# A recurrence of 8,192 steps on VectorE and ScalarE, cut into two chains of 512 channels

**Profile.** One profiled execution on the slowest core, in us unless ns is written; L12 is line 12 of the kernel. 1 busy time (PEld: TensorE's weight loads), 2 busy tenths in 40 slices (PEclk: granted clock), 3 DMA queues, 4 the chain that ended last, 5 costly groups with the idle time before them and its releaser, 6 DMA issues.

```text
span 3710.9 us, 50201 instructions; the slowest of 8 cores (3691.3 to 3710.9 us)
## 1 busy us (share of the span) xinstructions
PE 2080.1 (56%) x10180; PEld 1172.8 (32%) x10180; DVE 2441.8 (66%) x12121; ACT 1923.0 (52%) x10497; POOL 62.5 (2%) x161
## 2 busy tenths in 40 slices
PE   3776355555545555555555656555555566665532
PEld 2554233333323333323333333333233333332210
DVE  5776666666666666665566666666666666666655
ACT  4886445555555555545554555555555444555543
POOL 1000000000000000000000000000000000000000
PEclk7776677777676777777767777777778887777765
DMA  6664144333343333333333444343443444433321
GB/s 179 206 199 137 58 113 120 111 105 108 104 108 99 103 111 102 113 95 119 99 120 115 144 128 127 123 134 117 134 139 123 139 131 135 132 116 122 120 64 60
DMA packets 280239, 446.41 MB, mean 120 GB/s; under 512 B 31872, under 2 KB 162944, under 8 KB 275840
## 3 DMA queue, kind: packets, MB, share of 16 engines
q1 hardware_dynamic: 278496, 441.08, 39.5%
q0 software_dynamic: 1440, 2.12, 0.4%
HBM read 386.44 MB, written 58.73 MB: 120 GB/s over the span
## 4 chain that ended last, share of the span: by engine, by line
DVE 54%; ACT 34%; issue 9%; PE 1%; DMA 1%; POOL 0%; DVEq 0%; ACTq 0%; SPq 0%; POOLq 0%
DVE pk L638 42%; ACT d L752 34%; DVE pk L653 8%; DVE xnm L495 1%; DVE xnq L460 1%; DMA raw<-w 0%; PE pk L899 0%; PE pk L896 0%; DMA b_d<-b 0%; ACT d L772 0%; DVE pk L542 0%; PE pk L858 0%; ACT stage L762 0%; DVE mvm L488 0%; DMA s_d<-stage 0%
## 5 line engine op out<-in xcount | busy, mean ns | idle before, releaser
L638 DVE TENSOR_TENSOR_SCAN pk<-atab,d 128x16 f32<-128x16 f32 x8191 | 1639.1, 200 | 1230.2 <-ACT d L752 1067.8
L752 ACT ACTIVATE d<-pk 128x8 f32<-128x8 f32 x8192 | 1465.4, 179 | 1739.8 <-DVE pk L638 1578.3
L913 PE MATMUL pk<-xfT,w1r 128*128 128x256 bf16 x4096 | 716.9, 334 | 1067.5 <-ACT h_odd L789 589.1
L913 PEld LDWEIGHTS pk<-xfT,w1r 128*128 128x128 bf16 x4096 | 445.5, 116 | 1387.0 <-issue 1259.3
L653 DVE TENSOR_SCALAR pk<-pk,al,b_sb 128x128 f32<-128x128 f32 x1024 | 408.0, 398 | 0.0
L884 PE MATMUL pk<-xsT,wb_sb 128*128 128x256 bf16 x1984 | 356.6, 342 | 0.0
L931 PE MATMUL pk<-w2r,h_odd 128*128 128x512 bf16 x1024 | 323.0, 457 | 30.4 <-DVE qb L575 15.2
L884 PEld LDWEIGHTS pk<-xsT,wb_sb 128*128 128x128 bf16 x1984 | 242.1, 122 | 80.1 <-issue 8.2
L772 ACT ACTIVATE d<-pk 128x128 f32<-128x128 f32 x496 | 188.2, 379 | 0.0
L881 PE MATMUL pk<-sel,bBt 128*128 128x256 bf16 x248 | 84.5, 341 | 172.2 <-ACT d L772 150.6
L931 PE MATMUL pk<-w2r,raw 128*128 128x512 bf16 x512 | 173.7, 484 | 0.2 <-DMA w2r<-s_d 0.2
(11 more groups left out here) (86 smaller groups left out, 1405.0 us busy)
## 6 DMA issues: line engine op xcount, KB each, us to landing
w1r<-s_d SPq DMA_DIRECT2D x512, 256.0 KB, 3.2
w2r<-s_d SPq DMA_DIRECT2D x1024, 128.0 KB, 3.1
raw<-w SPq DMA_DIRECT2D x32, 1024.0 KB, 6.7
xq<-xp SPq DMA_DIRECT2D x32, 512.0 KB, 4.6
xw<-xm SPq DMA_DIRECT2D x32, 512.0 KB, 4.8
s_d<-stage SPq DMA_DIRECT2D x64, 256.0 KB, 6.5
q_d<-qb SPq DMA_DIRECT2D x64, 256.0 KB, 2.1
raw<-xm SPq DMA_DIRECT2D x32, 512.0 KB, 4.4
```

What stands on the lines that cost most here:

```text
L638: i = vector.tensor_tensor_scan(out=u_ps[t % 8], data0=(amtab if t == HALF else atab), data1=d1[:, 16 * sl:16 * sl + 16], initial=0.0, op0 ...
L752: i = scalar.activation(out=d1r[:, (t + 1) % RING, :, 0], in_=u_rd[t % 8], func=AF.Tanh)
L913: i = tensor.matmul(out=f1_ps[g % 2], lhsT=w1r[g % 3][:, 128 * dc:128 * (dc + 1)], rhs=xfT[i_ % 2][:, 256 * dc:256 * (dc + 1)], start=(dc ...
```

**Timings so far.**

| | before |
|---|---|
| time, median of 3 runs | 3709.26 us (3705.58 to 3714.5) |
| profiled execution | 3712.44 us |
| its span, slowest of 8 cores | 3710.9 us |
| TensorE (PE) matmul busy | 2080.1 us, 56% |
| VectorE (DVE) busy | 2441.8 us, 66% |
| ScalarE (ACT) busy | 1923.0 us, 52% |
| DMA | 446.41 MB, mean 120 GB/s |
| chain that ended last | DVE 54%, ACT 34%, issue 9%, PE 1%, DMA 1% |

**Task.**

```python
xn = _layernorm(x)                       # x: (4, 8192, 1024)
# s: a recurrence over the 8192 positions, 1024 channels side by side
Bx = einsum('bld,ed->ble', xn, W_B) + b_B
h = zeros
for t in range(8192):
    h = tanh(A * h + Bx[:, t])           # A: (1024,)
    hs[t] = h
s = einsum('lbd,ed->lbe', hs, W_C) + b_C
# g: a feed-forward part on the same xn, weights binarized
bw1 = mean(abs(w1), axis=1) * sign(w1)   # (4096, 1024), bw2 likewise (1024, 4096)
f = gelu(xn @ bw1.T + b1, approximate=False)
g = silu(f @ bw2.T + b2)
out = x + s * g
```

**Modification.**

- Each step becomes two scans and two tanhs, one pair for channels 0 to 511, one for 512 to 1023, with semaphores and PSUM banks of their own (banks 0 and 7).
- In the first 4,096 steps, the tanhs write h into PSUM, beside u, and the scans read h from there and pairs (A, Bx) from `d1`. In the later steps h is written to `d1` as before.
- One list of layer norm tiles for both halves, all before step 4,096; tiles of `xm` go to DRAM through `xmT`, and a DMA brings them back for both uses. The normalizing operation is cut from 256 to 128 columns, eight instead of four.
- z of the first product: one multiplication by a broadcast column instead of a multiplication and an addition with two scalar columns; b1 is added as the bias of GELU.
- b_B and b_C enter by float32 matmuls of one row, instead of three bfloat16 terms in a matmul of 128 rows.
- The results of the second product are taken from PSUM in 24 operations on a denser or sparser grid of steps (two slots in seven below `h` = 14, three from there on); `FS` goes from 665 to 672.

```diff
-FS = 665
+FS = 672
+EV2 = (("z1", 0), ("z2", 0), ("z1", 1), ("z2", 1), ("q", 0), ("q", 1))
+LN_TILES = [("s", _k) for _k in range(4)]
...
+        _win = [t for t in range(LN_BASE[_n], LN_BASE[_n] + 64) if t % 7 in (2, 4, 6)]
...
+        bank = [pk[0].ap(), pk[7].ap()]
+        u_ps = [[bank[w][:, 8 * p:8 * (p + 1)] for p in range(8)] for w in range(2)]
+        u_rd = [[pairs(u_ps[w][p]) for p in range(8)] for w in range(2)]
+        h_ps = [[bank[w][:, 64 + 8 * p:64 + 8 * (p + 1)] for p in range(8)] for w in range(2)]
+        h_wr = [[pairs(h_ps[w][p]) for p in range(8)] for w in range(2)]
...
-                i = vector.tensor_tensor_scan(
-                    out=u_ps[t % 8], data0=(amtab if t == HALF else atab), data1=d1[:, 16 * sl:16 * sl + 16],
-                    initial=0.0, op0=ALU.mult, op1=ALU.add)
-                if t > 0:
-                    i._wait_ge(s_h, t)
-                i.then_inc(s_u, 1)
+                for w in range(2):
+                    d1s = d1[:, 16 * sl + 8 * w:16 * sl + 8 * w + 8]
+                    if t < HALF:
+                        i = vector.tensor_tensor_scan(
+                            out=u_ps[w][t % 8], data0=h_ps[w][t % 8], data1=d1s,
+                            initial=0.0, op0=ALU.mult, op1=ALU.add)
+                    else:
+                        i = vector.tensor_tensor_scan(
+                            out=u_ps[w][t % 8], data0=(amtab if t == HALF else atab)[:, 8 * w:8 * w + 8], data1=d1s,
+                            initial=0.0, op0=ALU.mult, op1=ALU.add)
+                    if t > 0:
+                        i._wait_ge(s_h[w], t)
+                    i.then_inc(s_u[w], 1)
...
-                    i = vector.tensor_scalar(out=cs, in0=cs, scalar1=al1[:, c:c + 1], scalar2=b1_sb[:, c:c + 1],
-                                             op0=ALU.mult, op1=ALU.add)
+                    i = vector.tensor_tensor(out=cs, in0=cs, in1=al1[:, c:c + 1].to_broadcast([128, 128]),
+                                             op=ALU.mult)
...
-                i = scalar.activation(out=d1r[:, (t + 1) % RING, :, 0], in_=u_rd[t % 8], func=AF.Tanh)
-                i._wait_ge(s_u, t + 1)
-                i.then_inc(s_h, 1)
+                for w in range(2):
+                    if t < HALF - 1:
+                        h_out = h_wr[w][(t + 1) % 8]
+                    else:
+                        h_out = d1r[:, (t + 1) % RING, 4 * w:4 * w + 4, 0]
+                    i = scalar.activation(out=h_out, in_=u_rd[w][t % 8], func=AF.Tanh)
+                    i._wait_ge(s_u[w], t + 1)
+                    i.then_inc(s_h[w], 1)
...
-                tensor.matmul(out=wc_ps, lhsT=sel[:, 0:128], rhs=bCt[:, 512 * f:512 * (f + 1)],
+                tensor.matmul(out=wc_ps, lhsT=ones[0:1, 0:128], rhs=bC_sb[0:1, 512 * f:512 * (f + 1)],
                               start=True, stop=False)
```

More of the change, by code:

```diff
@@ L46, in f2_step, with three, ev_list @@
     return p_base(h) + 4 * k
+def three(h):
+    return h >= 14
+def ev_list(h):
+    return EV3 if three(h) else EV2
 def ev_step(h, n):
-    return p_base(h) + 133 + 7 * (n // 3) + (1, 3, 5)[n % 3]
+    if three(h):
+        return p_base(h) + 133 + 7 * (n // 3) + (2, 3, 5)[n % 3]
+    return p_base(h) + 133 + 7 * (n // 2) + (3, 5)[n % 2]
 def th_step(h, n):
-    return p_base(h) + 133 + 7 * (n // 3) + (2, 4, 7)[n % 3]
+    if three(h):
+        return p_base(h) + 133 + 7 * (n // 3) + (4, 5, 7)[n % 3]
+    return p_base(h) + 133 + 7 * (n // 2) + (4, 7)[n % 2]
 def bx_step(b, v):
@@ L66, in bxe_step @@
     return s + 7 * (j % 4)
[L70 to L78, removed]
-    else:
[L80 to L86, removed]
+EV2 = (("z1", 0), ("z2", 0), ("z1", 1), ("z2", 1), ("q", 0), ("q", 1))
+EV3 = (("z1", 0), ("z2", 0), ("z1", 1), ("z2", 1), ("q", 0), ("", 0), ("q", 1))
+LN_TILES = [("s", _k) for _k in range(4)]
+LN_BASE = [None, None, 0, 46]
+for _m in range(2 * NJ):
+    if _m % 2 == 1:
+        LN_TILES.append(("m", _m // 2))
+    elif 4 + _m // 2 < NB:
+        LN_TILES.append(("s", 4 + _m // 2))
+    else:
+        continue
+    LN_BASE.append(96 + 64 * _m)
+NLN = len(LN_TILES)
+assert NLN == NB + NJ
+LN_OF = {_x: _n for _n, _x in enumerate(LN_TILES)}
+LN_AT = {}
+LN_STEP = {}
+for _n in range(2, NLN):
+    if _n < 4:
+        _win = [t for t in range(LN_BASE[_n], LN_BASE[_n] + 46) if t % 7 not in (0, 3)]
+    else:
+        _win = [t for t in range(LN_BASE[_n], LN_BASE[_n] + 64) if t % 7 in (2, 4, 6)]
+    for _i, _t in enumerate(_win):
+        LN_AT[_t] = (_n, _i)
+        LN_STEP[_n, _i] = _t
+LN_TR = {LN_STEP[_n, 18] + 1: _n for _n in range(2, NLN)}
 OUT_AT = {}
@@ L114 @@
 ST_AT = {SIGN_STEP[16 * c + 8 * f + 7] + 1: (c, f) for c in range(HC) for f in range(2)}
-ALV_STEPS = [t for t in range(AL_STEP[HC - 1] + 7, FS) if t % 7 in (0, 1, 3, 5)][:5]
+ALV_STEPS = [t for t in range(AL_STEP[HC - 1] + 13, FS) if t % 7 in (0, 1, 3, 5)][:5]
 assert ALV_STEPS[4] < FS - 10, (ALV_STEPS, FS)
@@ L121 @@
 F2_AT = {f2_step(n): n for n in range(NPS * HC)}
+XF_AT = {i: FS + 448 * (i - 1) + 8 for i in range(2, NI)}
 W1_AT = {f1_step(g - 3) + 8: g for g in range(3, NI * HC)}
@@ L126 @@
 BXE_AT.update({bxe_step(b, j): (b, j) for b in range(1, NB) for j in range(16)})
-EV_AT = {ev_step(h, n): (h, n) for h in range(NPS) for n in range(28)}
+EV_AT = {ev_step(h, n): (h, n) for h in range(NPS) for n in range(4 * len(ev_list(h)))}
 TH_AT = {}
@@ L199, in build_nc @@
         onesh = sb("onesh", 128)
-        sel = sb("sel", 256, BF16)
+        ones = sb("ones", 256)
         zero = sb("zero", 512, BF16)
[L202 to L205, removed]
+        bB_sb = sb("bB_sb", D)
+        bC_sb = sb("bC_sb", D)
         al1 = sb("al1", HC)
@@ L231, in build_nc, with pairs @@
         pk = [E(nc.psum_tensor(f"pk{i}", [128, 512], F32)) for i in range(8)]
-        u_ps = [pk[0].ap()[:, 16 * p:16 * (p + 1)] for p in range(8)]
-        u_rd = [u_ps[p].rearrange("p (c k) -> p c k", k=2)[:, :, 1] for p in range(8)]
+        def pairs(ap):
+            return ap.rearrange("p (c k) -> p c k", k=2)[:, :, 1]
+        bank = [pk[0].ap(), pk[7].ap()]
[3 more added lines that the diff above has]
+        h_wr = [[pairs(h_ps[w][p]) for p in range(8)] for w in range(2)]
         f1_ps = [pk[1 + p].ap()[:, 0:256] for p in range(2)]
@@ L238, in build_nc @@
         bx_ps = [pk[5].ap()[:, 256 * p:256 * (p + 1)] for p in range(2)]
[L239 to L242, removed]
+        tr_q = pk[6].bitcast(BF16).ap()
+        wc_ps = pk[6].ap()
+        fin_ps = [pk[6].ap(), pk[5].ap()]
         def sm(name):
             return E(nc.semaphore(name))
-        s_u, s_h = sm("s_u"), sm("s_h")
+        s_u = [sm("s_uA"), sm("s_uB")]
+        s_h = [sm("s_hA"), sm("s_hB")]
+        s_aev = sm("s_aev")
         s_c = [sm(f"s_c{i}") for i in range(10)]
-        s_pre, s_pool, s_bt, s_bsp = sm("s_pre"), sm("s_pool"), sm("s_bt"), sm("s_bsp")
-        s_b3 = [sm(f"s_b3{r}") for r in range(3)]
+        s_pre, s_pool = sm("s_pre"), sm("s_pool")
         s_wb = [sm(f"s_wb{i}") for i in range(DC)]
@@ L254, in build_nc @@
         s_xq = [sm(f"s_xq{i}") for i in range(2)]
-        s_xw = [sm(f"s_xw{i}") for i in range(2)]
         s_bsq, s_agq, s_vq, s_rq, s_nq, s_tq, s_eq = [sm(f"s_q{i}") for i in range(7)]
-        s_bsm, s_agm, s_vm, s_rm, s_nm, s_tm, s_em = [sm(f"s_m{i}") for i in range(7)]
-        s_xst = [sm(f"s_xst{i}") for i in range(2)]
+        s_xst = sm("s_xst")
         s_xsl = [sm(f"s_xsl{i}") for i in range(2)]
+        s_xf = [sm(f"s_xf{i}") for i in range(2)]
         s_bxm, s_bxe, s_bxd = sm("s_bxm"), sm("s_bxe"), sm("s_bxd")
@@ L304, in _ @@
                                    in_=stage[c % 2][:, 1024 * f:1024 * (f + 1)]).then_inc(s_ss[c % 2][f], 16)
[L305 to L318, removed]
+                if t in LN_AT and LN_AT[t][1] == 19 and LN_AT[t][0] + 2 < NLN:
+                    n = LN_AT[t][0] + 2
+                    what, k = LN_TILES[n]
+                    src = xp if what == "s" else xm
+                    sync.wait_ge(s_nq, 8 * (n - 1))
+                    sync.dma_start(out=xq[n % 2], in_=src[128 * k:128 * (k + 1), :]).then_inc(s_xq[n % 2], 16)
+                if t - 1 in LN_AT and LN_AT[t - 1][1] == 26:
+                    n = LN_AT[t - 1][0]
+                    what, j = LN_TILES[n]
+                    if what == "m" and j % 2 == 1:
+                        i = j // 2
+                        sync.wait_ge(s_eq, 4 * (n + 1))
+                        sync.dma_start(out=xnt_d[i, :, :], in_=xmT).then_inc(s_xst, 16)
+                for i in [i for i in range(NI) if t == (XF_AT[i] if i >= 2 else 480 + 140 * i)]:
+                    sync.wait_ge(s_xst, 16 * (i + 1))
+                    if i >= 2:
+                        sync.wait_ge(s_f1, HC * (i - 1))
+                    sync.dma_start(out=xfT[i % 2], in_=xnt_d[i, :, :]).then_inc(s_xf[i % 2], 16)
                 if t == FS - 15:
@@ L359, in _ @@
                     jq = j - 1 if f else j
```

(114 more changed lines are left out.)

139 lines of the change are left out of this document (33 added, 106 removed).

**After the run.** Faster: a run takes 4.0% less time than it did.

| | before | after |
|---|---|---|
| time, median of 4 runs | 3708.25 us (3705.58 to 3714.5) | 3561.43 us (3550.68 to 3568.22) |
| ratio | | 0.9599, 95% interval 0.9571 to 0.9627 |
| span of the profiled execution | 3710.9 us | 3556.7 us |
| PE matmul busy | 2080.1 us | 2368.4 us |
| DVE busy | 2441.8 us | 2787.6 us |

A forecast was written before the change was run, and what follows sets the result against it. The prediction took the recurrence of 8,192 scan and tanh steps to set the time. Gains of 119 and 82 us, less 50 for copies and 8 for signs, made 143 us less: 3565 us, 3450 to 3700 with 8 in 10.

The forecast's parts named there:

- The loops of 0.40 and 0.425 us: Recurrence step after the change: 0.40 us in the first half, 0.425 in the second, with scan 0.185 and tanh 0.177.
- 27 ns off the tanh for its PSUM target: First half's tanh writes PSUM instead of SBUF: ScalarE shows 302 ns for SBUF and 275 for PSUM, so a 0.40 loop.
- a step of 0.42 us wherever it also held a product: VectorE step with a 277 ns product: 0.10 + 0.10 + 0.22 = 0.42 us, in about 60% of the first half's steps.
- ScalarE steps of 0.53 with a 379 ns copy and 0.46 with a 302 ns sign: 496 copies make steps of about 0.53 us, signs 0.46 in the first 672; charged 50 and 8 us.
- 0.10 for each of the pair: Engines carry two starts of 0.10 us each ahead of any other operation in a step.
- to a TensorE with slack: The biases' float32 products go to TensorE, which was said to have slack; no time was charged for them.
- one 277 ns product in place of one of 400 ns: On VectorE the product of z, 0.40 us before, becomes an operation like the 277 ns product.
- the 143 forecast: Total gain over the kernel before: 143 us less, giving about 3565 us.
- 119, 82 and -8 forecast before 50 for the copies: Gains: first half after the signs 119 us, second half 82, signs -8; copies -50 besides.
- The way named for the other side: Second scan can't begin before the first ends: half the steps take 0.52 us, kernel about 3900 us; slower had 0.17.

**Why the prediction came out right, and which of its terms were wrong.**

**The main cause.** A step of the recurrence lasts as long as the loop of scan and tanh, and cutting the 1,024 channels into two chains made that loop shorter, by 0.020 us in either half: from 0.446 us before to 0.425 in the second half, and to 0.406 in the first, where h in PSUM takes off another 0.020. With the chains joined again and all else of the change kept, a step took 0.426 and 0.445 us and the kernel 3697.81 us instead of 3561.43, ratio 0.9949 to the kernel before against 0.9599. The forecast read from the start times that durations overlap, an operation beginning 0.10 us after the scan before it began, so that two scans and two tanhs fit into one step. That holds: the second scan begins 0.09 us after the first (a pair of 0.173 us scans lasts 0.26). The loops of 0.40 and 0.425 us were added up from estimates, 0.185 for the scan, 0.177 for the tanh and 0.03 for each way between them. In the second half the scan took 0.177 and the tanh 0.175, which leaves 0.073 for both ways: the sum came out because the scan was set too long and the ways too short.

**h in PSUM.** The forecast took 27 ns off the tanh for its PSUM target, read from two other operations of ScalarE; the tanh took 159 ns into PSUM and 175 into SBUF, 16 ns less, and the scan that reads h from PSUM 173 instead of 177. With h in SBUF in the first half too, the kernel took 3615.77 us, 54 us more, and windows of 400 us in both halves held steps of 0.427 us. The page "ScalarE: Activation LUTs" of the Trainium skill, in its section "Step-by-step: what each stage is for", calls PSUM ScalarE's lower-latency port; the trace agrees, with these 16 ns.

**What was wrong: the price of other operations within a step.** The forecast let VectorE set a step of 0.42 us wherever it also held a product, and ScalarE steps of 0.53 with a 379 ns copy and 0.46 with a 302 ns sign, about 58 us for the last two. None of these came in this size. In the first half steps with a sign had a median of 0.406 us, the same as plain ones, and so had steps with the 283 ns product (0.407). A copy in the timeline of ScalarE after the change:

```profile
1212.91 0.23 ACT L726 ACTIVATE pk<-pk 128x4 f32<-128x4 f32 x2 [0.18 <-DVE pk L599]
1213.05 0.38 ACT L746 ACTIVATE d<-pk 128x128 f32<-128x128 f32 x1
1213.32 0.23 ACT L726 ACTIVATE pk<-pk 128x4 f32<-128x4 f32 x2
1213.75 0.23 ACT L726 ACTIVATE pk<-pk 128x4 f32<-128x4 f32 x2 [0.20 <-DVE pk L599]
```

The next tanh begins 0.27 us after the copy began: the 0.38 us copy overlaps it by 0.11, and the pair of tanhs before it held only 0.14 us, not 0.20. The step is 0.41 and the next 0.43, so a copy costs some 0.02 us in the first half and not 0.10; in the second half the median step with a copy, and the one behind it, is 0.425, and it costs nothing. The mistake was to add 0.10 for each of the pair and let only 0.04 to 0.06 overlap at the end.

**What was missing: TensorE is not off the path.** The forecast sent the float32 bias products "to a TensorE with slack". TensorE was busy 56% of the span, but a mean over the span says nothing of the stage of the signs. The windows of all engines from 100 to 340 us, before and after (length; busy time and count of TensorE, its weight loads, VectorE, ScalarE and GpSimd; granted clock, DMA share, GB/s):

```profile
100.00:340.00 240.00, 186.82 (x806) 124.89 (x804) 170.32 (x862) 188.72 (x988) 4.85 (x12) 0.74 0.63 196
```

```profile
100.00:340.00 240.00, 206.14 (x781) 132.65 (x779) 183.53 (x1362) 195.11 (x1440) 5.78 (x14) 0.64 0.61 196
```

TensorE was busy for 78% of this stage before and for 86% after, and there the kernel lost: the 240 us held 528 steps before and 494 after, at a mean granted TensorE clock of 0.74 and 0.64. Later stalls look like this one (timeline after the change, at 654 us; L841 and L844 for the recurrence, L873 the first product of the feed-forward part):

```profile
653.77 1.22 PE L841 MATMUL pk<-ones,bB_sb 1*128 1x256 f32 x2
...
654.92 1.89 PE L844 MATMUL pk<-xsT,wb_sb 128*128 128x256 bf16 x8
656.60 3.62 PE L873 MATMUL pk<-xfT,w1r 128*128 128x256 bf16 x16
658.55 0.30 DVE L619 TENSOR_TENSOR pk<-pk,al 128x128 f32<-128x128 f32 x1 [2.36 <-PE pk L873]
```

VectorE stands 2.36 us at the product L619, whose matmul comes on TensorE behind 1.22 us of bias products and 1.89 us with W_B, and with it stands the recurrence, since the next scans come after L619 in program order. With the two bias products in bfloat16 their time on TensorE fell from 334 to 112 us and the kernel took 3489.47 us, ratio 0.9390. So the float32 form cost 72 us, some 4.5 of them ahead of the first step: more than a quarter of the 250 us that the shorter median steps are worth (4,096 x 0.040 + 4,096 x 0.021) was lost there, and the change as made nets 147. The quicker loop is not the main reason for the waits: the steps of the changed kernel lie 106 us in sum above their medians; with the chains joined again 84 us of this stood all the same, and with the quicker loop and the products in bfloat16 33. The page "FP8 and Floating Point Precision" of the Trainium skill, section "TensorE Precision Notes", says that true float32 takes four passes through the array. Here a bias product of 256 columns took 2 x 576 ns in float32 and 326 ns in bfloat16, 3.5 times as long; the trace roughly agrees, at mean granted clocks of 0.72 and 0.76 on the two cores.

**z.** z is the product that scales the first matmul's result. The forecast counted it as one 277 ns product in place of one of 400 ns, but gave no price of its own. With the old form put back, a multiplication and an addition with two scalar columns, the kernel took 3606.93 us, 45 us more: behind two scans the 0.40 us operation makes a step of 0.48, while one of 283 ns is free. The price is paid by ScalarE, where GELU with its bias column takes 362 ns instead of 271; that hides in the step. "ScalarE: Activation LUTs" of the Trainium skill, section "What ACT_TABLE_LOAD costs", gives about 93 ns for each such pointer operand; the trace agrees, with 91.

**The sum.** 3565 us was forecast and 3561.43 measured, but so close a hit is luck: two errors of about 100 us cancelled. The shorter median steps were worth 250 us, 107 more than the 143 forecast. Of these 107, 58 had been charged to ScalarE's long operations, some 26 belong to the first 672 steps, to which the forecast gave no gain, and the rest lies in steps a few ns shorter than forecast. Waits that the forecast put at nothing took 99 us back, some 70 of them behind the float32 products. The three stretches were worth 108 us (steps 672 to 4095), 61 us (4096 on) and -19 us (28 to 671), against 119, 82 and -8 forecast before 50 for the copies. The way named for the other side, the second scan waiting for the end of the first, did not come: the pair lasts 0.26 us. The other parts of the change (the layer norm in one list, the new grid of steps for the second product, the later start of the first) had no run of their own; with the chains joined, they, z, the biases and h in PSUM left 18 us of gain together.

**What to carry to other kernels.**

A sequential recurrence of small operations pays for latency, so split it into chains as long as the engines can start the second operation before the first has ended; read that from start times in the timeline, not from durations. And before an engine off the loop is given more work, look at each stage for its slack, not at the mean over the span: here float32 products of one row, some 3.5 times as long as in bfloat16, took back 72 us although TensorE was idle for a third of the span. An operation in front of the recurrence in program order stalls the whole of it when its own input is late, so few such operations should wait for an engine near its limit.

**What the runs showed of the hardware that was not expected.**

- The scan's time depends on its length far more than the tanh's: 16 elements 199 to 200 ns, 8 elements 173 to 177; tanh with 8 and 4 elements 179 and 175 ns into SBUF, 162 and 159 ns into PSUM.
- A column operand instead of an immediate has its price on ScalarE (GELU 271 ns, with the bias column 362), and on VectorE the two-column form of z took 398 to 405 ns, the broadcast product 276 to 286.
- With 222 us of float32 matmul work gone, the mean granted TensorE clock between 100 and 340 us was 0.74 instead of 0.64, as it had been before the change. Four float32 matmuls of 512 columns took 3.76 us in a stretch at 0.50 (1.2 GHz) and 1.96 us at 1.00 (2.4 GHz). How much of the 72 us is the clock and how much the products' own time, no run here separated.
